# Moving the scale and residual of a graph's finish from GpSimd to VectorE, and one hidden tile of each half graph from ScalarE to VectorE

## The edit

VectorE does the product with gamma and the residual sum as two new steps of its own finish, so `s_fin` counts five steps a graph in place of three and `s_gam` goes. GpSimd's `scale` goes. Tile 14 of chunks 0 and 4 of each graph is made by VectorE into a new tile `hidv`, several chunks ahead of its use, and no longer by ScalarE. VectorE's layer loop has one more round unrolled.

```diff
+    MADE = {0: 14}
+        hidv = sb("hidv", [P, 2, len(MADE), P])
...
+                    sp.wait_ge(s_hidv, (b - 1) * 2 * len(MADE))      # SyncE, ahead of load_ab
+                    sp.sem_inc(s_sturn)
...
-                            if m == PJ:
-                                pe.wait_ge(s_hida, b * CHUNKS + c + 1)
-                            made = hid[:, piece % HR, m % PIECE, :] if m < PJ else hida[:, c % AR, m - PJ, :]
+                            half, i = c // HALF, c % HALF
+                            if MADE.get(i) == m:
+                                pe.wait_ge(s_hidv, (b * 2 + half) * len(MADE) + i + 1)
+                                made = hidv[:, half, i, :]
+                            elif m < PJ:
+                                made = hid[:, piece % HR, m % PIECE, :]
+                            else:
+                                if m == PJ or MADE.get(i) == PJ:
+                                    pe.wait_ge(s_hida, b * CHUNKS + c + 1)
+                                made = hida[:, c % AR, m - PJ, :]
...
                 for m in tiles:                                      # ScalarE, relus
+                    if MADE.get(i) == PJ + m:
+                        continue
...
-            def scale(b):                                            # GpSimd
-                pool.wait_ge(s_fin, 3 * b + 1)
-                nc.gpsimd.tensor_tensor(fin[:, 1, :], fin[:, 0, :], gammaB[:, :], ALU.mult).then_inc(s_gam, 1)
-                pool.wait_ge(s_gam, 2 * b + 1)
-                nc.gpsimd.tensor_tensor(fin[:, 2, :], fin[:, 1, :],
-                                        x_all[:, bass.ds(b, 1), :].rearrange("p g n -> p (g n)"), ALU.add)\
-                    .then_inc(s_gam, 1)
...
                 if k == 1:                                           # VectorE, finish
-                    dve.wait_ge(s_gam, 2 * b + 2)
+                    dve.wait_ge(s_fin, 5 * b + 1)
+                    nc.vector.tensor_tensor(fin[:, 1, :], fin[:, 0, :], gammaB[:, :], ALU.mult).then_inc(s_fin, 1)
+                if k == 2:
+                    dve.wait_ge(s_fin, 5 * b + 2)
+                    nc.vector.tensor_tensor(fin[:, 2, :], fin[:, 1, :],
+                                            x_all[:, bass.ds(b, 1), :].rearrange("p g n -> p (g n)"), ALU.add)\
+                        .then_inc(s_fin, 1)
+                if k == 3:
+                    dve.wait_ge(s_fin, 5 * b + 3)
                     nc.vector.bn_stats(fst[:, :], fin[:, 2, :]).then_inc(s_fin, 1)
...
-            FINISH = {(0, 0): 0, (3, 3): 1, (4, 3): 2, (7, 4): 3, (7, 8): 4}
+            FINISH = {(0, 0): 0, (1, 4): 1, (2, 4): 2, (3, 4): 3, (4, 4): 4, (7, 4): 5, (7, 8): 6}
...
+            def make(b, half, i):
+                ab_of = ab[:, :, :, :].rearrange("p b t n -> p (b t n)")
+                at = b % 2 * (2 * P)
+                j = (half * HALF + i) * J + MADE[i]
+                ops = (ALU.add, ALU.max) if MADE[i] >= PJ else (ALU.max, ALU.min)
+                nc.vector.tensor_scalar(hidv[:, half, i, :], ab_of[:, bass.ds(at, P)], ab_of[:, bass.ds(at + (P + j), 1)],
+                                        0.0 if MADE[i] >= PJ else BIG, *ops).then_inc(s_hidv, 1)
+            MAKE_AT = 6
...
+                        if m == MAKE_AT and c % HALF - 1 in MADE:    # VectorE, edge_graph
+                            half = c // HALF
+                            if half == 0:
+                                make(b, 1, c % HALF - 1)
+                            elif not last:
+                                if c % HALF == 1:
+                                    loaded(b + 1)
+                                make(b + 1, 0, c % HALF - 1)
```

More of the change, by code:

```diff
@@ L232, in graph_layers_kernel @@
         s_hida = sem("hidden_of_scalar_ready")
+        s_hidv = sem("hidden_of_vector_ready")
         s_z = sem("z_bank_ready")
@@ L239, in graph_layers_kernel @@
         s_fin = sem("finish_step")
-        s_gam = sem("scaled_and_residual_added")
         s_fsd = sem("finish_deviation")
@@ L255, in graph_layers_kernel, with run_layers @@
         LAGS = 5
-        def run_layers(engine, steps):
-            for t in range(LAGS + 1):
+        def run_layers(engine, steps, ahead=LAGS + 1):
+            for t in range(ahead):
                 steps(t, [0 <= t - lag < GROUPS for lag in range(LAGS + 1)])
-            with engine.Fori(LAGS + 1, GROUPS) as t:
+            with engine.Fori(ahead, GROUPS) as t:
                 steps(t, [True] * (LAGS + 1))
@@ L733, in finish_deviation @@
             def finish_deviation(b):
-                act.wait_ge(s_fin, 3 * b + 3)
+                act.wait_ge(s_fin, 5 * b + 5)
                 nc.scalar.activation(fsd[:, 0:1], fmv[:, 1:2], ACT.Sqrt, bias=eps_c[:, 0:1]).then_inc(s_fsd, 1)
@@ L844, in hidden @@
                     pool.sem_inc(s_pturn)
-                for m in range(PIECE if h % PER == 0 else PIECE - AJ):
+                for m in range(PIECE if h % PER == 0 else MADE.get(h // PER % HALF, PJ) - PIECE if MADE.get(h // PER % HALF, PJ) < PJ else PIECE - AJ):
                     j = h * PIECE + m
@@ L849, in hidden @@
                 last.then_inc(s_hid, 1)
-            def scale(b):
-                pool.wait_ge(s_fin, 3 * b + 1)
-                nc.gpsimd.tensor_tensor(fin[:, 1, :], fin[:, 0, :], gammaB[:, :], ALU.mult).then_inc(s_gam, 1)
-                pool.wait_ge(s_gam, 2 * b + 1)
-                nc.gpsimd.tensor_tensor(fin[:, 2, :], fin[:, 1, :],
-                                        x_all[:, bass.ds(b, 1), :].rearrange("p g n -> p (g n)"), ALU.add)\
-                    .then_inc(s_gam, 1)
-            SCALE_AT = 6
             def edge_graph(b, half, buf):
@@ L865, in edge_graph @@
                     hidden(b, buf, h, False)
-                    if h == SCALE_AT:
-                        scale(b - 1)
             pool.wait_ge(s_ab2[0], 32)
@@ L885, in _ @@
                     edge_graph(p * 2 + k, p, k)
-            scale(GRAPHS - 1)
         @block.vector
@@ L1045, in layers @@
                 if on[2]: l1_attention(t - 2)
-            run_layers(dve, layers)
+            run_layers(dve, layers, LAGS + 2)
             def finish(b, k):
@@ L1054, in finish @@
                 if k == 1:
-                    dve.wait_ge(s_gam, 2 * b + 2)
+                    dve.wait_ge(s_fin, 5 * b + 1)
[7 more added lines that the diff above has]
+                    dve.wait_ge(s_fin, 5 * b + 3)
                     nc.vector.bn_stats(fst[:, :], fin[:, 2, :]).then_inc(s_fin, 1)
-                if k == 2:
+                if k == 4:
                     nc.vector.bn_aggr(fmv[:, :], fst[:, :]).then_inc(s_fin, 1)
-                if k == 3:
+                if k == 5:
                     dve.wait_ge(s_fsd, b + 1)
                     nc.vector.reciprocal(fsd[:, 1:2], fsd[:, 0:1]).then_inc(s_frd, 1)
-                if k == 4:
+                if k == 6:
                     dve.wait_ge(s_frd, b + 1)
@@ L1081, in weigh, with loaded @@
                                         ALU.mult).then_inc(s_wk, 1)
+            def loaded(n):
+                dve.wait_ge(s_ab2[0], (n // 2) * 32 + 32)
+                free(dve, s_ab2[1], ((n + 1) // 2) * 32)
+            def make(b, half, i):
[6 more added lines that the diff above has]
+            MAKE_AT = 6
             def edge_graph(b, first, last):
@@ L1094, in edge_graph @@
                             if c == 0 and m == 2 and not first:
-                                dve.wait_ge(s_fin, 3 * b - 2)
-                            if FINISH.get((c, m)) == 2 and not first:
-                                dve.wait_ge(s_fin, 3 * b - 1)
+                                dve.wait_ge(s_fin, 5 * b - 4)
+                            if FINISH.get((c, m)) == 4 and not first:
+                                dve.wait_ge(s_fin, 5 * b - 1)
                             dve.wait_ge(s_acc, b * P + c * J + m - 1)
@@ L1110, in edge_graph @@
                             weigh(g + 1, b + (c + 1) // CHUNKS, (c + 1) % CHUNKS)
+            dve.wait_ge(s_ab2[0], 32)
+            for i in MADE:
+                make(0, 0, i)
             l2_sum(LAST)
@@ L1119, in _ @@
             edge_graph(GRAPHS - 1, False, True)
-            for k in range(5):
-                if k == 2:
-                    dve.wait_ge(s_fin, 3 * GRAPHS - 1)
+            for k in range(7):
+                if k == 4:
+                    dve.wait_ge(s_fin, 5 * GRAPHS - 1)
                 finish(GRAPHS - 1, k)
```

## What the kernel has to compute

```python
hi = einsum('bsh,hk->bsk', x, W1[:H]);  hj = einsum('bsh,hk->bsk', x, W1[H:])
h = relu(hi[:, :, None, :] + hj[:, None, :, :] + b1)      # 128x128 pairs of nodes, 128 hidden features
y = layernorm(einsum('bijk,kl->bijl', h, W2) + b2) * gamma + beta
out = einsum('bij,bijh->bih', adj, y)
x = layernorm(x + out)                                    # the finish of a graph
```

## The kernel as it stood

| what | value |
|---|---|
| time, median of 3 runs | 2930.89 us (2929.18 to 2932.6) |
| the profiled execution's own time | 2926.47 us |
| its span in the trace | 2924.6 us |
| GpSimd (POOL) busy, whole span | 2716.0 us, 93% |
| ScalarE (ACT) busy, whole span | 2790.5 us, 95% |
| VectorE (DVE) busy, whole span | 2644.2 us, 90% |
| TensorE (PE) busy, whole span | 2636.2 us, 90% |
| from 1000 to 1900 us, busy | POOL 895.75, ACT 897.75, DVE 850.03, PE 835.07 us |
| granted clock of TensorE from 1000 to 1900 us | 1.00 |
| share of the chain that ended last | POOL 74%, issue 12%, ACT 7%, PE 4% |

### Profiler output for the unedited kernel

How to read it: one execution, slowest core, us unless ns; L and a number is a source line. 1 busy time by engine, 2 the same in 40 slices (tenths; PEclk the granted TensorE clock), 3 DMA queues, 4 the chain that set the end, 5 groups by cost and what they waited for, 6 DMA issues and landing times.

```text
span 2924.6 us, 101287 instructions
## 1 busy us (share of the span) xinstructions
PE 2636.2 (90%) x20130; PEld 2403.7 (82%) x20130; DVE 2644.2 (90%) x10517; ACT 2790.5 (95%) x18627; POOL 2716.0 (93%) x7515
## 2 busy tenths in 40 slices
PE   5888699999999999999999999999999999999997
PEld 4776488888888888888888888888888888888887
DVE  4878389999999999999999999999999999999998
ACT  3888599999999999999999999999999999999998
POOL 2556599999999999999999999999999999999998
PEclk9999899999999999999999999999999999999999
DMA  3343200000000000000000000000000000000000
GB/s 95 111 123 104 61 18 8 5 8 8 8 8 8 5 8 8 8 8 8 6 7 8 8 8 8 7 6 8 8 8 8 8 6 8 8 8 8 8 5 7
DMA packets 117243, 56.31 MB, mean 19 GB/s; under 512 B 32064, under 2 KB 115520, under 8 KB 117056
## 3 DMA queue, kind: packets, MB, share of 16 engines
q1 hardware_dynamic: 117056, 54.69, 6.9%
HBM read 35.78 MB, written 18.87 MB: 19 GB/s over the span
## 4 chain that ended last, share of the span: by engine, by line
POOL 74%; issue 12%; ACT 7%; PE 4%; DVE 1%; POOLq 1%; DMA 0%; SPq 0%; ACTq 0%; DVEq 0%
POOL hid L847 73%; ACT y L588 2%; ACT junk L722 1%; PE psum L400 1%; POOL fin L853 1%; ACT att L625 1%; PE psum L487 1%; DVE acc L1102 1%; POOLq L844 0%; PE psum L520 0%; PE psum L446 0%; ACT supp L655 0%; DMA rowB<-in_L_gnn_b_dram 0%; ACT crest L579 0%; ACT adjT L579 0%
## 5 line engine op out<-in xcount | busy, mean ns | idle before, releaser
L847 POOL TENSOR_SCALAR hid<-ab 128x128 f32<-128x128 f32 x7168 | 2481.5, 366 | 0.0
L1102 DVE SCALAR_TENSOR_TENSOR acc<-psum,wt,acc 128x128 f32<-128x128 f32 x8064 | 2154.3, 337 | 53.9
L722 ACT ACTIVATE junk<-psum 128x128 f32<-128x128 f32 x8192 | 2161.2, 384 | 7.9 <-PE psum L559 1.5
L722 ACT ACTIVATION_READ_ACCUMULATOR junk<-psum 128x1 f32 x8192 | 2042.5, 317 | 0.0
L559 PEld LDWEIGHTS psum<-w2c,hid 128*128 128x128 f32 x14336 | 1930.2, 192 | 70.6
L559 PE MATMUL psum<-w2c,hid 128*128 128x128 f32 x14336 | 1933.1, 275 | 0.0
L552 PE MATMUL psum<-cb,ones 128*128 128x512 bf16 x2048 | 782.1, 382 | 191.0 <-POOL hid L847 125.1
L712 ACT ACTIVATE hida<-ab 128x128 f32 (+1 forms) x1024 | 513.2, 514 | 0.0
L552 PEld LDWEIGHTS psum<-cb,ones 128*128 128x128 bf16 x2048 | 202.7, 99 | 297.6 <-DVE acc L1102 285.3
L559 PE MATMUL psum<-w2c,hida 128*128 128x128 f32 x2048 | 312.4, 275 | 0.0
L559 PEld LDWEIGHTS psum<-w2c,hida 128*128 128x128 f32 x2048 | 269.8, 192 | 0.1
(11 more groups left out here) (124 smaller groups left out, 1203.9 us busy)
## 6 DMA issues: line engine op xcount, KB each, us to landing
cb<-c_kept SPq DMA_DIRECT2D x512, 10.5 KB
c_kept<-c SPq DMA_DIRECT2D x48, 128.0 KB, 3.0
xq<-in_x_dram SPq DMA_DIRECT2D x16, 256.0 KB, 2.8
adjq<-in_adj_dram SPq DMA_DIRECT2D x16, 256.0 KB, 2.9
x_all<-in_x_dram SPq DMA_DIRECT2D x16, 256.0 KB, 3.4
adj_all<-in_adj_dram SPq DMA_DIRECT2D x16, 256.0 KB, 3.8
adjr<-in_adj_dram SPq DMA_DIRECT2D x16, 256.0 KB, 2.8
a_kept<-ats SPq DMA_DIRECT2D x16, 256.0 KB, 2.4
```

The source lines that it names most:

```text
L722: last = nc.scalar.activation(junk[:, slot * J + m, :], z_of(c, m), ACT.Square, accum_out=ss[:, slot, m:m + 1])
L847: last = nc.gpsimd.tensor_scalar(hid[:, h % HR, m, :], ab[:, buf, 0, :], BIG, ab[:, buf, 1, j:j + 1], ALU.min, ALU.max)
L1102: nc.vector.scalar_tensor_tensor(out=a, in0=z_of(c, m), scalar=wt[:, slot, m:m + 1], in1=before, op0=ALU.mult, op1=ALU.add).then_inc(s_acc, 1)
```

## A guess before measuring

VectorE was to replace GpSimd as the bound: 39.83 - 1.06 + 0.80 to 0.95, put at 39.6 to 39.7 us a graph, saves 13 to 17 us over 63 graphs; likeliest 2914 us, range 2880 to 2942 us.

## Measured

Run time went down by 0.84%.

| what | before | after |
|---|---|---|
| time, median of 4 runs each | 2930.82 us | 2908.54 us (2907.19 to 2910.99) |
| ratio, 95% interval | | 0.9916 (0.9904 to 0.9928) |
| the profiled execution's own time, and its span | 2926.47 and 2924.6 us | 2909.69 and 2907.7 us |
| share of the chain that ended last | POOL 74%, ACT 7%, DVE 1% | ACT 47%, DVE 28%, POOL 0% |

What follows compares the result with a forecast made beforehand.

Steps and rivals of the forecast that it cites:

- 39.83 - 1.06 + 0.80 to 0.95: Long stage, per graph: period before, less VectorE's waits for ScalarE, plus VectorE's four new operations; written as 39.6 to 39.7 us.
- half of VectorE's waits kept: Milder form of the slower case: half of VectorE's waits for ScalarE's deviation stay, giving about 2945 us.
- GpSimd loses 1.10 us a graph: Long stage: product, a 0.18 us wait and sum leave GpSimd, which had no idle time; 1.10 us a graph.
- GpSimd's floor: Long stage: 112 tiles at 0.346 us, 38.75 us a graph; 2863 us, reached only if VectorE hid the new work.
- ScalarE "should not bind": Long stage: ScalarE, close behind GpSimd, loses two relus of 0.29 us, 0.58 us a graph, so should not bind.
- VectorE takes over as the bound at 39.6 to 39.7 us: Long stage: with four more 128x128 operations and little room, VectorE sets the graph's time, saving about 0.2 to 0.3 us.
- the 1.06 us of waits for ScalarE: VectorE's idle time at the reciprocal, 23.9 us in 900 us, 1.06 us a graph; the only waits that can shrink.
- VectorE's waits for ScalarE's deviation shrink: At VectorE's reciprocal: its 1.06 us of waits a graph can shrink when the other engines run faster.
- the way to 2945 to 2984 us: Strongest opposite case: the deviation waits stay, VectorE's 0.85 us comes on top, 54 us in all; slower by over 0.2%: 0.18.
- 68 us: Saving over 63 graphs if GpSimd alone set the time and lost its 1.10 us in each.

Runs made afterwards that it cites:

- ScalarE relieved: Changed kernel, ScalarE's lone relu put ahead of the deviation in two chunks of a graph: median 2912.92 us, ratio 0.9917, two runs near 2896 us, four 2911.6 to 2914.9 us.
- GpSimd and ScalarE relieved together: Changed kernel with ScalarE's lone relu ahead of the deviation and GpSimd leaving out tile 13 of chunks 2 and 6 of each graph: 2882.34 us, ratio 0.9822.

## Review

### Why the prediction was right in size and wrong in its bound

The forecast was 2914 us, within 2880 to 2942 us, from a saving of 0.2 to 0.3 us a graph; measured were 2908.54 us and 0.26 us a graph. The way to that number does not hold. Its own terms add up to a little less than was written: 39.83 - 1.06 + 0.80 to 0.95 is 39.57 to 39.72 us, a saving of 0.11 to 0.26 us a graph or 7 to 16 us; and with half of VectorE's waits kept the time would be 2951 us, not 2945 us.

**GpSimd loses 1.10 us a graph: right, but it kept only 0.3 us of it.** The step took a tile's 0.346 us as fixed, so that GpSimd's floor would be 38.75 us. In the changed kernel a tile takes 0.3532 us, and 112 of them 39.56 us. GpSimd never came to wait. About 0.8 us of the 1.10 us were given back. Some 0.6 us of that are tiles stretched by VectorE's operations on SBUF alone; the rest is an undisturbed tile of 0.346 us where it was 0.344 us in the trace before, which no run explains. The stretch is shown: with these operations reading their first input from PSUM (and ScalarE relieved, below) a tile took 0.347 us again, GpSimd still making all 112, and the time fell to 0.9778 of the kernel before, while with ScalarE relieved and SBUF inputs the median stayed at 0.9917. The Trainium skill has this under "SBUF — State Buffer", section "Who interferes with whom": GpSimd shares a pair of SBUF ports with VectorE, and this pair is an exclusive lock. A VectorE instruction with two SBUF inputs contends with a GpSimd instruction that reads SBUF, and so does one in a two-port mode, which `tensor_scalar` can enter. The traces agree: the product with both inputs in SBUF took 432 ns on average, and the tile after one of them took 0.48 us in place of 0.37 us; with one input in PSUM it took 280 ns.

**ScalarE "should not bind", for it loses two relus of 0.29 us: wrong, and the step that failed.** Giving relus away saved ScalarE nothing. Where the relu ahead of the deviation is gone, the deviation waits for the last of the squares' sums, and the stretch between two chunks' squares is 1.27 us, where with both relus it is 1.15 us. With both relus back and only the finish moved, ScalarE needed the same 39.55 us a graph and the ratio was 0.9919. With two tiles less for GpSimd in each graph the kernel stayed at 0.9907, GpSimd began to wait (21.1 us in 900 us), VectorE too (6.9 us), and ScalarE did not. So ScalarE caps the changed kernel at 39.5 us, whatever GpSimd saves.

**VectorE takes over as the bound at 39.6 to 39.7 us: wrong, though it is not far behind.** It has next to no waits left in the changed kernel (0.4 us in 900 us), but ScalarE holds the same period where VectorE has room ahead of its reciprocal: 10.2 us in 900 us with the finish moved and no tile, 6.9 us with two tiles less for GpSimd. With ScalarE alone relieved, the best execution ran at 39.36 us, and there VectorE was the bound: it waited for nobody, and TensorE never waited for a tile of GpSimd. With GpSimd and ScalarE relieved together and VectorE's operations unchanged, a graph took 39.16 us and the kernel 0.9822 of the time before, again with VectorE as the bound. The forecast counted all of VectorE's busy time as work, and left room only in the 1.06 us of waits for ScalarE. But part of that busy time was waiting for GpSimd inside the instructions: the product of a chunk's inverse deviations and the adjacency, the weights, took 254 ns in the changed kernel and 174 ns with an input in PSUM, over eight in a graph up to 0.6 us. That the wrong bound came out at 39.6 us, beside the real 39.55 us, is chance.

**VectorE's waits for ScalarE's deviation shrink: right.** The idle time ahead of the reciprocal went from 23.9 to 0.4 us in 900 us, so the way to 2945 to 2984 us, in which they stay, was not taken.

The main cause of the outcome is then this. The whole gain comes from the finish leaving GpSimd, with or without the moved tile (0.9919 and 0.9916). It is 22 us and not 68 us because ScalarE, which the forecast ruled out as a bound, caps a graph at 39.55 us (shown by the two runs above, in which both other engines waited), and GpSimd, stretched by VectorE's SBUF operations, stands at the same height: TensorE takes its tiles 0.40 us after they end, and GpSimd has no lead over it. Relief of one alone left the median ratio at 0.9907 to 0.9917; relief of both gave 0.9822, with VectorE the next limit. The moved tile adds nothing to the change. With it alone, on the kernel before, the ratio was 1.0064, most of it from undisturbed tiles 0.347 us apart in place of 0.344 us. What is open: what sets that distance, and why the kernel with ScalarE alone relieved ran at 2896 us twice and at 2912 to 2915 us four times.

### What to carry to other kernels

- Before moving work from one engine to a neighbour, look at whether the two can stretch each other's instructions. A duration in a trace is no constant, and an engine's busy time can hold waits: compare the same operation's duration where its neighbour is idle or its input lies elsewhere.
- An instruction that stands between a result and its user may cost nothing, so that taking it away saves nothing. Ask what fills the wait before giving it to another engine.
- When three engines are 94% busy or more, expect the next limit right behind the first, and test it by relieving two at once. See, too, whether the relief of one shortens the instructions of another.
- An engine without idle time need not be the bound. Look at how long its results lie before they are used.

### What the runs showed of the hardware

- ScalarE's squares with a sum start every 0.25 us, but their records grow from 0.26 to 0.53 us over a run of chunks and fall back after a wait. The starts get no slower as the records grow; read as a backlog, it sets how long a user of the last sum must wait: 0.65 us after the last square's start (1507.89 to 1508.54).
- With no VectorE operation reading SBUF alone, GpSimd's records of a 128x128 tile were 1757 ns long on average while tiles started every 0.347 us. With such operations in the stream they were 376 ns long.
- GpSimd's undisturbed 128x128 tiles started 0.344 us apart in the traces of three kernels, 0.346 us in three and 0.347 us in two, 0.9% from least to most. In a kernel that GpSimd binds, with 112 tiles in each of 63 graphs, that is an estimated 21 us.
